# Moving the routing split and the rotary products by one slot in an eight-layer hybrid kernel

## The diff under test

In the capped feed-forward, the split of the routing weights (part 5) moves on VectorE from slot 12 to slot 11, right behind part 4, for passes 1 to 3; as a guest (pass 0) it stays at piece 12. In the rotary layer, the four rotary products move from pieces 10 to 13 to pieces 9 to 12 on TensorE and VectorE, the value product and its copies from piece 14 to 13, and the second half of the layer norm on ScalarE from piece 8 to 7, again for passes 1 to 3 only. GpSimd's pieces stay where they are. No instruction is added or removed.

```diff
@@ rotary_attention
+    late = lambda p: 1 if p == 0 else 0
+
     def tensor(pe, p, n):
...
-        if 10 <= n < 14:
-            c = n - 10
+        if 9 <= n - late(p) < 13:
+            c = n - 9 - late(p)
             pe.wait_ge(s["n_out"], p + 1)
             if c:
                 pe.wait_ge(s["roped"], 4 * p + c)
...
-        if n == 14:
+        if n == 13 + late(p):
             pe.wait_ge(s["roped"], 4 * p + 4)
...
     def scalar(act, p, n):
         if n == 6:
             prepare_scalar(k, act, s, p, 0)
-        if n == 8:
+        if n == 7 + late(p):
             prepare_scalar(k, act, s, p, 1)
-        if n == 14:
+        if n == 13 + late(p):
             act.wait_ge(s["proj"], 5 * p + 5)
...
     def vector(dve, p, n):
-        if 10 <= n < 14:
-            c = n - 10
+        if 9 <= n - late(p) < 13:
+            c = n - 9 - late(p)
             dve.wait_ge(s["proj"], 5 * p + c + 1)
@@ capped_ffn, vector
-        if n in (5, 6, 7, 8, 11, 12, 13):
-            route_vector(k, dve, s, link, buf, p, (5, 6, 7, 8, 11, 12, 13).index(n), E1, K1, None, "seg1", True)
+        apart = 12 if p == 0 else 11
+        for part, at in enumerate((5, 6, 7, 8, 11, apart, 13)):
+            if n == at:
+                route_vector(k, dve, s, link, buf, p, part, E1, K1, None, "seg1", True)
```

## The program it belongs to

```python
# rotary attention: 16 heads of 8, causal
Q, K, V = proj(W_Q), proj(W_K), proj(W_V)
Q, K = x * cos + x_flip * sin          # for each of Q and K
attn = softmax(mask(Q @ K.T / sqrt(8)))
out = (attn @ V) @ W_O
...
# capped feed-forward: 32 experts, 4 for each token, 128 tokens at most for each expert
probs = softmax(x @ gate_w.T)
topk_w, topk_idx = top_k(probs, 4)
topk_w = topk_w / sum(topk_w)
gate = where(pos < 128, topk_w, 0)     # pos: the token's place in its expert's queue
routed = sum over chosen experts of gate * (silu(x @ Wg) * (x @ Wu)) @ Wd
out = routed + (silu(x @ Sg) * (x @ Su)) @ Sd
```

## The kernel as it stood

| | before |
|---|---|
| time, median of three runs | 1981.18 us (1976.21 to 1981.56) |
| the profiled execution: its time | 1978.65 us |
| the profiled execution: its span | 1976.9 us |
| mean granted clock of TensorE, share of full speed | 0.963 |
| TensorE busy (matmul) | 1798.7 us, 91% |
| VectorE busy | 1485.6 us, 75% |
| ScalarE busy | 901.3 us, 46% |
| GpSimd busy | 755.8 us, 38% |

### One profiled run, no edit

The page is one execution under the profiler, slowest core; times in us unless marked ns, Lnnn a source line. Parts: engine busy times, 40 slices in busy tenths (PEclk is TensorE's granted clock), DMA queues, the critical chain, the costliest instruction groups (busy, mean ns, idle before and its releaser), DMA issues. The chain is left out here.

```text
span 1976.9 us, 23849 instructions
## 1 busy us (share of the span) xinstructions
PE 1798.7 (91%) x7598; PEld 946.4 (48%) x7605; DVE 1485.6 (75%) x2434; ACT 901.3 (46%) x2117; POOL 755.8 (38%) x850
## 2 busy tenths in 40 slices
PE   7979999999998899999998999988888988889999
PEld 2346654555554565556665555533333323335555
DVE  5868865555556588757666877699999999988776
ACT  2335544554545454445554323555464554333332
POOL 4832222333333222412220000189889788760000
PEclk9989999999999999979998999999999999899999
DMA  6000000000000000010000000000000000000000
GB/s 249 1 0 1 1 0 1 1 1 1 1 1 1 1 1 1 0 44 1 1 1 1 1 0 0 17 0 11 5 6 11 1 17 0 0 0 1 3 4 17
DMA packets 9788, 20.14 MB, mean 10 GB/s; under 512 B 1088, under 2 KB 8384, under 8 KB 8768
## 3 DMA queue, kind: packets, MB, share of 16 engines
q1 hardware_dynamic: 9664, 18.62, 2.7%
HBM read 14.42 MB, written 1.05 MB: 8 GB/s over the span
## 5 line engine op out<-in xcount | busy, mean ns | idle before, releaser
L2110 POOL TENSOR_TENSOR ssm_hc<-ssm_h,ssm_cm 128x512 f32<-128x512 f32 x256 | 327.3, 1296 | 58.0 <-DVE ssm_h L2165 57.0
L2049 PE MATMUL banks<-ssm_hc,const 128*128 128x512 f32 x512 | 281.2, 631 | 33.9 <-POOL ssm_hc L2110 23.1
L307 PE MATMUL banks<-ffn_x_high,up_high 128*128 128x512 f32 x544 | 282.6, 519 | 10.3 <-ACT ffn_s1g L857 6.2
L2094 ACT ACTIVATE banks<-banks,a_neg 128x510 f32<-128x510 f32 x256 | 168.2, 659 | 208.1 <-PE banks L2027 206.8
L2165 DVE TENSOR_TENSOR_SCAN ssm_h<-banks,ssm_dbx 128x512 f32<-128x512 f32 x208 | 249.4, 1211 | 10.6 <-ACT banks L2094 5.5
L308 PE MATMUL banks<-ffn_x_low,up_high 128*128 128x512 f32 x544 | 216.0, 397 | 0.0
L309 PE MATMUL banks<-ffn_x_high,up_low 128*128 128x512 f32 x544 | 215.9, 397 | 0.0
L343 POOL TENSOR_TENSOR x_norm<-x_centred,x_square 128x512 f32<-128x512 f32 x32 | 41.6, 1299 | 425.1 <-ACT x_square L338 425.1
L1502 POOL TENSOR_SCALAR wide_pin<-wide_pin,wide_rden 128x256 f32<-128x256 f32 x256 | 117.6, 478 | 223.0 <-DVE wide_rden L1520 223.0
L1735 ACT ACTIVATE ffn_th<-banks 128x512 f32<-128x512 f32 (+1 forms) x136 | 81.2, 597 | 238.4 <-PE banks L309 195.8
L1771 DVE SCALAR_TENSOR_TENSOR ffn_p<-ffn_th,banks 128x512 f32<-128x512 f32 (+1 forms) x136 | 93.0, 684 | 77.9 <-ACT ffn_th L1735 77.0
(11 more groups left out here) (231 smaller groups left out, 3472.6 us busy)
## 6 DMA issues: line engine op xcount, KB each, us to landing
ssm_packed<-ssm_parts SPq DMA_DIRECT2D x48, 64.0 KB, 2.0
up_whole<-in_up SPq DMA_DIRECT2D x1, 2304.0 KB, 15.0
weights<-in_weights SPq DMA_DIRECT2D x1, 2048.0 KB, 22.4
up_whole<-in_up SPq DMA_DIRECT2D x1, 2048.0 KB, 8.0
half<-in_half SPq DMA_DIRECT2D x1, 1440.0 KB, 17.9
weights<-in_weights SPq DMA_DIRECT2D x1, 1168.0 KB, 25.1
weights<-in_weights SPq DMA_DIRECT2D x1, 1152.0 KB, 8.0
const<-in_const SPq DMA_DIRECT2D x1, 1042.0 KB, 10.0
```

What stands on the lines that cost most here:

```text
L307: pe.matmul(out, w_high, x_high, start=True, stop=False)
L2049: pe.matmul(k.bank[5][:], k.c("hot")[:, P - row:2 * P - row], hc[:, i % HOLD, :], start=(i % NP == 0), stop=(i % NP == NP - 1)).then_inc(s ...
L2094: act.activation(spot_i, spot_i, ACT.Exp, scale=k.a_neg[:, i % NP:i % NP + 1]).then_inc(s["da"], 1)
L2110: pool.tensor_tensor(hc[:, i % HOLD, :], h[:, i % HOLD, :], cm[:, i // NP % 2, :], ALU.mult) \
```

## On the chip

New time over old: 0.9896, so faster.

The changed kernel takes 1958.5 us (median of four, 1954.21 to 1960.88) against 1978.99 us before, run beside it: a ratio of 0.9896 with a 95% interval of 0.9874 to 0.9917. That is 20.5 us, nearly twice the 11.0 us forecast.

What follows compares the result with a forecast made beforehand. TensorE was taken to set the pace in the capped feed-forward: 6 x 1.92 = 11.5 us gained, zero from the rotary layer, less 0.5 us for new waits, so 1981.2 - 11.0 = 1970.2 us, range 1964.5 to 1976.5 us.

Steps and rivals of the forecast that it cites:

- The wait of the turn: Capped feed-forward: TensorE's turn of the routing rows starts 1.92 us earlier in each of six passes, 11.5 us in all.
- The next up product: Capped feed-forward: TensorE reaches it just as the three products delayed 1.4 us would stop holding it; no new wait counted.
- The rotary layer: All pieces move together by one slot, the normalised input staying one piece ahead of the products: zero, give or take 1 us.
- The way to the other side: Capped feed-forward: VectorE's queue bounds the stretch, only 5.8 us won, about 1975.4 us; chance of within 0.3% is 0.17.

## Review

### Why the gain was forecast on the right side and at half its size

The change put VectorE's split of the routing weights ahead of three of its products, so that TensorE's turn of the routing rows waits for it less, and moved the rotary pieces by one slot. The forecast was a gain of 11.0 us, to 1970.2 us, and no lower than 1964.5 us; measured were 20.5 us, 1958.5 against 1978.99 us.

*The wait of the turn: right.* The forecast took 1.92 us off each of six waits, 11.5 us in all, and left about 0.9 us each. Measured were 11.6 us (17.1 to 5.5 us) and 0.94 us in the pass compared. The next up product, which the forecast had TensorE reach just when it was free to run, did not wait.

*The clock: the term that was missing.* This is the step that failed. The sum counted idle time at its face value and took TensorE's speed as given, so it put what a long wait does to the clock at nothing, without a reason. But behind five of the six waits of about 2.85 us the granted clock fell from 1.00 to 0.50, from 2.4 to 1.2 GHz, for about 3.5 or 7 us, and the products there ran slower: four that take 1.93 us at the higher clock took 3.68 us. By the granted clock, summed over these layers, that lost 11.9 us; with waits of 0.9 us the clock stayed at 1.00 throughout these layers. The main cause of the measured 20.5 us is therefore one event, the shorter wait, which pays twice: 11.6 us of idle time and about as much of clock. Together these make 23.5 us, and the two capped layers became 22.3 us shorter. This was shown from both sides. With the long wait kept but filled with products whose results are not used, the kernel became 12 us faster (1968.4 against 1980.18 us). With the short wait stretched to its old length, and VectorE's new order kept, the whole gain was gone (1978.52 against 1980.18 us).

The Trainium skill, page "TensorE: Matmul & The Clock Gate", section "Part 1: The HAM clock gate (the "warmup" mystery)", says that the engine's default is the slow clock and that activity releases it, with 1.2 and 2.4 GHz as the two states. The trace agrees: the stretches read 0.50 and 1.00, and the extra products, whose results nobody uses, kept the clock at 1.00.

*How it was overlooked.* The forecast looked at one pass in the timeline. It was the only one of the six whose wait no low clock followed. The row that held the hint is the one of granted clock: 0.93 and 0.97 in the stretches of 50 us that hold the later waits of the first capped layer (1125 to 1175 and 1175 to 1225 us), and 1.00 in the same stretches after the change. The kernel held a hint too: in five of its layer functions it already ends a layer with three extra products whose results nobody uses, by a helper called `keep_clock`, the same that filled the long wait.

*The rotary layer: about right, with a reason that does not fit.* Zero, give or take 1 us, was forecast, because all pieces were to move together and the normalised input to stay one piece ahead of the products. But GpSimd, which writes that input, kept its place, and TensorE's 0.6 us of waits for it vanished, while its waits for `rot_pt` grew from 6.5 to 8.0 us. With the rotary pieces alone the kernel took 1978.84 against 1980.18 us, 0.4 to 3.8 us faster by the interval. The layer itself took as long as before in nearly all profiles, so the small difference is not placed.

*The way to the other side: it fell.* It held that VectorE's queue would let only 5.8 us through. In the pass compared, VectorE did come to its work behind the copied rows only about 1 us earlier, counted from the start of the layer, which is its own idle time there. But no new wait of TensorE took back the rest: its waits for the split shrank by 11.6 us.

*What stays open.* Why one wait of the same length is followed by no low clock, another by 3.5 us and another by 7 us. All six waits took 2.83 to 2.85 us and the work around them is alike from pass to pass; no run here tells these cases apart.

### What to carry to other kernels

Price a wait of TensorE by its idle time and by what the granted clock does behind it: read the clock in short stretches behind every one of the recurring waits, not behind one. Where a wait cannot be shortened, try putting work into it: here the engine kept its speed behind it, which was worth 12 us of 1980 with the turn no earlier. And where a consumer waits at a fixed slot, try moving the consumer behind its engine's next work before moving the producer ahead of others: the turn one slot later removed the whole wait (1952.46 us), the split one slot earlier two thirds of it (1958.5 us).

### What the hardware showed that was not expected

An idle stretch of TensorE of 2.2 to 2.3 us was followed by half speed in six cases of six, one of about 2.85 us in fourteen of eighteen over three kernels (five of six in the kernel before), and one of 0.9 us in none of twelve over two kernels; the low stretches lasted about 3.5 or 7 us. So the length of the wait alone does not decide it: in these runs the shorter of the two long waits met half speed more often. A kernel of about 1980 us lost some 12 us to this in two of its eight layers, with a mean granted clock of 0.963 that hid it among the losses of other layers: it was 0.92 from 820 to 1062 us, most of which is the rotary layer, and 0.95 in the state-space layer, before and after alike.
